# A state-space mixer with gated feed-forward: plain fp32 matmuls in place of three fp32r passes

## What was changed

Every dense product takes its fp32 operands directly: one matmul for each contraction tile. The functions that make high and low parts are gone on all engines, as are the buffers for them. The normalized input stays in one fp32 tile, and projection weights arrive by DMA in a ring of six buffers that TensorE reads directly; a buffer is refilled when both halves of its last tile are projected. The output products read the gated result and the scaled output weights in place. The spreading of the decays (L844) stays fp32r.

```diff
-def split_terms(hi, lo, xhi, xlo):
-    return ((hi, xhi), (hi, xlo), (lo, xhi))
 # prologue, SyncE
-            for n in range(AHEAD):
-                if n >= 2:
-                    sp.wait_ge(s_al, n - 1)
-                sp.dma_start(w[0][:, n % 2, :], d["wt"][n]).then_inc(s_aw[n % 2], 16)
+            for n in range(RING):
+                sp.dma_start(wring[:, n, :], d["wt"][n]).then_inc(wring_in[n], 16)
 # prologue, TensorE (dt_, router_, base_ and first_ in the same way)
-                return three(bank("dt", h), [(wt[:, k * P:(k + 1) * P], xt[:, k, h * HALF:(h + 1) * HALF])
-                                             for k in range(KT) for wt, xt in split_terms(wdth, wdtl, xnh, xnl)])
+                return sum_over(bank("dt", h), [(wdt[:, k * P:(k + 1) * P], xnT[:, k, h * HALF:(h + 1) * HALF])
+                                                for k in range(KT)])
 # mixer, SyncE
             def load_w(g, n):
-                need(sp, w_lo, g, n - 1)
-                sp.dma_start(wraw[:, n % 2, :], d["wt"][g * NT + n]).then_inc(wraw_in[n % 2][0], 16)
+                need(sp, projected, g, 2 * (n - RING + 1))
+                sp.dma_start(wring[:, n % RING, :], d["wt"][g * NT + n]).then_inc(wring_in[n % RING], 16)
 # mixer, GpSimd
-            def low(g, n):
-                need(pool, w_hi, g, n + 1)
-                did(pool.tensor_tensor(wl[:, n % 3, :], wraw[:, n % 2, :], wh[:, n % 3, :], ALU.subtract), w_lo)
-            def low_out(g, i):
...
 # mixer, TensorE
             def project(g, n, h):
-                need(pe, w_hi, g, n + 1)
-                need(pe, w_lo, g, n + 1)
+                need(pe, ring_in[n % RING], g, 16 * (n // RING + 1))
...
                 for k in range(KT):
-                    for wt, xt in split_terms(wh, wl, xnh, xnl):
-                        mm = pe.matmul(bank(h), wt[:, n % 3, k * P:(k + 1) * P], xt[:, k, sl(h)],
-                                       start=i == 0, stop=i == 3 * KT - 1)
-                        i += 1
+                    mm = pe.matmul(bank(h), wring[:, n % RING, k * P:(k + 1) * P], xnT[:, k, sl(h)],
+                                   start=k == 0, stop=k == KT - 1)
             def output(g, m, back):
-                need(pe, g_lo, g, m + 1, back)
+                need(pe, gated, g, 2 * NP - 1 + m // CH, back)
+                if m == 0:
+                    need(pe, ow_scaled, g, NP, back)
...
-                    ghi = g_high(m)[:, p * P:(p + 1) * P]
-                    for gt, wt in split_terms(ghi, g_low(p, m), ow_high(p), ow_low(p)):
-                        mm = pe.matmul(bank(OUT_BANKS[m % 4]), gt, wt, start=i == 0, stop=i == 3 * NP - 1)
-                        i += 1
+                for p in range(NP):
+                    mm = pe.matmul(bank(OUT_BANKS[m % 4]), gT[:, p, chunk(m)], ow[:, p, :],
+                                   start=p == 0, stop=p == NP - 1)
 # mixer, ScalarE: high, high_out, high_g and their calls removed
 # mixer, VectorE: low_out, low_g and their calls removed
```

More of the change, by code:

```diff
@@ L38 @@
 NT = 2 + 2 * NP
-AHEAD = 3
+RING = 6
 EPS = 1e-5
@@ L42, with prologue @@
 LORA_SCALE = 2.0
-def split_terms(hi, lo, xhi, xlo):
-    return ((hi, xhi), (hi, xlo), (lo, xhi))
[L50 to L57, removed]
+def prologue(nc, d, xnT, c, wring, wring_in, stored, cpar_early):
     with ExitStack() as ctx:
@@ L72, in prologue @@
         rstd = sb("rstd", [P, NC])
-        wdt, wdth, wdtl = sb("wdt", [P, KT * P]), sb("wdth", [P, KT * P], F32R), sb("wdtl", [P, KT * P], F32R)
+        wdt = sb("wdt", [P, KT * P])
         RA = E_ * R_ + E_
-        wra, wrah, wral = sb("wra", [P, KT * RA]), sb("wrah", [P, KT * RA], F32R), sb("wral", [P, KT * RA], F32R)
-        wb, wbh, wbl = sb("wb", [P, KT * HID]), sb("wbh", [P, KT * HID], F32R), sb("wbl", [P, KT * HID], F32R)
+        wra = sb("wra", [P, KT * RA])
+        wb = sb("wb", [P, KT * HID])
         bt = sb("bt", [P, HID])
@@ L112, in prologue @@
         s_stat, s_ve, s_rstd, s_xn = sem("stat"), sem("ve_s"), sem("rstd_s"), sem("xn")
-        s_hi, s_lo = sem("wsplit_hi"), sem("wsplit_lo")
-        s_xh, s_xl = sem("xn_hi"), sem("xn_lo")
+        s_xt = sem("xn_turned")
         s_fill = sem("p_fill")
@@ L120, in prologue @@
         s_ff, s_th, s_f2 = sem("ff_sum"), sem("ff_tanh"), sem("ff_done")
-        s_aw, s_ah, s_al = [sem("ahead_in0"), sem("ahead_in1")], sem("ahead_hi"), sem("ahead_lo")
         block = ctx.enter_context(nc.Block())
@@ L144, in made @@
             eng.wait_ge(s_fill, number[kind, i] + 1)
[L146 to L149, removed]
         @block.sync
@@ L193, in _ @@
                 pool.memset(iot[:, e:e + 1], float(e)).then_inc(s_const, 1)
-            pool.wait_ge(s_hi, 1)
-            pool.tensor_tensor(wdtl[:, :], wdt[:, :], wdth[:, :], ALU.subtract).then_inc(s_lo, 1)
             for b in range(2):
@@ L199, in _ @@
                 pool.tensor_tensor(rstd[:, hb], ve[:, hb], mhalf[:, hb], ALU.pow).then_inc(s_rstd, 1)
[L200 to L205, removed]
             pool.memset(c["tri"][:, :], 1.0).then_inc(s_const, 1)
@@ L217, in _, with sum_over @@
         def _(pe):
-            def three(out, terms):
+            def sum_over(out, terms, first=True, last=True):
                 for i, (wt, xt) in enumerate(terms):
-                    mm = pe.matmul(out, wt, xt, start=i == 0, stop=i == 3 * KT - 1)
+                    mm = pe.matmul(out, wt, xt, start=first and i == 0, stop=last and i == len(terms) - 1)
                 return mm
@@ L237, in dt_ @@
                 if h == 0:
-                    pe.wait_ge(s_lo, 1)
-                    pe.wait_ge(s_xl, NC)
-                return three(bank("dt", h), [(wt[:, k * P:(k + 1) * P], xt[:, k, h * HALF:(h + 1) * HALF])
-                                             for k in range(KT) for wt, xt in split_terms(wdth, wdtl, xnh, xnl)])
+                    pe.wait_ge(s_wd, 16)
+                    pe.wait_ge(s_xt, NC)
+                return sum_over(bank("dt", h), [(wdt[:, k * P:(k + 1) * P], xnT[:, k, h * HALF:(h + 1) * HALF])
+                                                for k in range(KT)])
             def router_(m):
                 if m == 0:
-                    pe.wait_ge(s_lo, 2)
+                    pe.wait_ge(s_wr, 16)
                 if m == 6:
                     pe.wait_ge(s_dv, 4)
-                return three(bank("router", m)[:, 0:RA], [(xt[:, k, m * P:(m + 1) * P], wt[:, k * RA:(k + 1) * RA])
-                                                          for k in range(KT)
-                                                          for wt, xt in split_terms(wrah, wral, xnh, xnl)])
+                return sum_over(bank("router", m)[:, 0:RA],
+                                [(xnT[:, k, m * P:(m + 1) * P], wra[:, k * RA:(k + 1) * RA]) for k in range(KT)])
             def base_(m):
                 if m == 0:
-                    pe.wait_ge(s_lo, 3)
+                    pe.wait_ge(s_wb, 16)
                 if m < 6:
@@ L258, in base_ @@
                     pe.wait_ge(s_ff, m - 5)
[L259 to L263, removed]
+                return sum_over(bank("base", m), [(xnT[:, k, m * P:(m + 1) * P], wb[:, k * HID:(k + 1) * HID])
+                                                  for k in range(KT)], last=False)
             def hT_(f):
@@ L291, in first_ @@
                 if h == 0:
-                    pe.wait_ge(s_al, 1)
+                    pe.wait_ge(wring_in[0], 16)
                 pe.wait_ge(s_T, 3 + h)
-                _, wh, wl = w
-                return three(bank("first", h), [(wt[:, 0, k * P:(k + 1) * P], xt[:, k, h * HALF:(h + 1) * HALF])
-                                                for k in range(KT) for wt, xt in split_terms(wh, wl, xnh, xnl)])
+                return sum_over(bank("first", h), [(wring[:, 0, k * P:(k + 1) * P],
+                                                    xnT[:, k, h * HALF:(h + 1) * HALF]) for k in range(KT)])
             steps = {"first": first_, "x": x_, "dt": dt_, "router": router_, "base": base_, "hT": hT_, "ffn": ffn_, "T": T_}
@@ L303, in _ @@
         def _(act):
[L304 to L308, removed]
             for m in range(NC):
                 made(act, "x", m)
[L311 to L314, removed]
+                act.copy(xnT[:, :, m * P:(m + 1) * P],
+                         bank("x", m).rearrange("p (k t) -> p k t", k=KT)).then_inc(s_xt, 1)
             def tanh(m):
@@ L320, in tanh @@
                 act.activation(th[:, m % 2, :], ff[:, m, :], ACT.Tanh, scale=0.5).then_inc(s_th, 1)
-            def ahead(n):
-                act.wait_ge(s_aw[n % 2], 16 * (n // 2 + 1))
-                act.copy(w[1][:, n, :], w[0][:, n % 2, :]).then_inc(s_ah, 1)
             act.wait_ge(s_par, 16)
@@ L338, in _ @@
             act.activation(ex[:, :, :], ex[:, :, :], ACT.Exp).then_inc(s_rx, 1)
-            for n in range(AHEAD):
-                ahead(n)
             for f in range(2):
@@ L375, in _ @@
```

(145 more changed lines are left out.)

## What the kernel has to compute

```python
xn = layernorm(x)
proj = xn @ in_proj_w.T                       # 512 -> 8192 gate + 8192 x + 1024 B + 1024 C + 128 dt
gate, xBC, dt = split(proj)
xBC = silu(causal_conv4(xBC) + conv_b)        # depthwise, 4 taps
hs, B, C = split(xBC)
y = ssd(hs, -exp(A_log), B, C, D, dt, dt_bias)  # chunked scan with decays, per head
g = y * silu(gate)
g = g * rsqrt(mean(g * g, over each of 8 groups) + eps) * norm_w
s = g @ out_w.T                               # 8192 -> 512
f = silu(xn @ W_base.T + b_base + top2_of_8_lora_experts(xn))
out = x + s * f
```

## The kernel as it stood

| what | value |
|---|---|
| median of 3 runs | 1935.5 us (1930.54, 1935.5, 1944.66) |
| span of the profiled execution, and its time | 1944.6 us, 1944.66 us |
| TensorE (PE) matmul busy | 1775.9 us, 91% |
| VectorE (DVE) busy | 1607.9 us, 83% |
| ScalarE (ACT) busy | 1212.5 us, 62% |
| GpSimd (POOL) busy | 1017.2 us, 52% |
| granted TensorE clock, 40 slices | 90% or more in each |
| chain that ended last, by engine | PE 41%, DVE 34%, issue 11%, ACT 8% |
| GpSimd low parts of weights (L677) | 252.0 us, 144 times |

### One profiled run, no edit

How to read it: one execution, slowest core, us unless ns; L and a number is a source line. 1 busy time by engine, 2 the same in 40 slices (tenths; PEclk the granted TensorE clock), 3 DMA queues, 4 the chain that set the end, 5 groups by cost and what they waited for, 6 DMA issues and landing times.

```text
span 1944.6 us, 33017 instructions
## 1 busy us (share of the span) xinstructions
PE 1775.9 (91%) x10240; PEld 1464.8 (75%) x10240; DVE 1607.9 (83%) x2373; ACT 1212.5 (62%) x2607; POOL 1017.2 (52%) x657
## 2 busy tenths in 40 slices
PE   6799899999899889999899898999899998999878
PEld 6577777877787777877788777887778777787767
DVE  7679996799949998599986999589995999859994
ACT  3277773777637676477746676377664677457671
POOL 2236662466605665166633666156661566426664
PEclk9999999999999999999999999999999999999999
DMA  2410100200111000100001001110011100010003
GB/s 104 130 63 23 28 23 9 77 23 28 28 54 28 23 29 21 66 23 28 24 15 71 28 23 27 33 50 28 23 27 60 28 23 29 15 66 28 28 7 130
DMA packets 45083, 76.28 MB, mean 39 GB/s; under 512 B 16736, under 2 KB 18784, under 8 KB 43744
## 3 DMA queue, kind: packets, MB, share of 16 engines
q1 hardware_dynamic: 44896, 73.97, 12.0%
HBM read 67.14 MB, written 6.82 MB: 38 GB/s over the span
## 4 chain that ended last, share of the span: by engine, by line
PE 41%; DVE 34%; issue 11%; ACT 8%; DVEq 1%; POOL 0%; ACTq 0%; DMA 0%; POOLq 0%; SPq 0%
DVE acc L1114 18%; PE ps L781 16%; PE ps L809 13%; DVE prev L1172 6%; DVE lm L1181 5%; PE ps L857 3%; PE ps L844 3%; ACT lm L975 2%; ACT zb L967 2%; PE ps L835 2%; PE ps L881 2%; PE ps L870 1%; DVE ow_r L1204 1%; DVE gT_r L1210 1%; ACT wh L948 1%
## 5 line engine op out<-in xcount | busy, mean ns | idle before, releaser
L781 PE MATMUL ps<-xnT_hi,wh 128*128 128x512 f32 x1152 | 479.3, 416 | 25.1 <-issue 13.6
L1114 DVE SCALAR_TENSOR_TENSOR acc<-raw,cpar,acc 128x1024 f32<-128x1024 f32 x216 | 419.1, 1940 | 49.1 <-ACT acc L957 44.0
L781 PE MATMUL ps<-xnT_lo,wh 128*128 128x512 f32 x1152 | 455.7, 396 | 0.0
L781 PE MATMUL ps<-xnT_hi,wl 128*128 128x512 f32 x1152 | 455.4, 395 | 0.0
L698 POOL TENSOR_TENSOR gT<-y,zb 128x512 f32<-128x512 f32 x128 | 246.0, 1922 | 299.6 <-DVE y L1197 299.6
L975 ACT ACTIVATE lm<-ps,sTg 128x128 f32<-128x128 f32 x1024 | 290.9, 374 | 111.9 <-PE ps L844 110.5
L677 POOL TENSOR_TENSOR wl<-wraw,wh 128x512 fp32r<-128x512 f32 x144 | 252.0, 1750 | 152.9 <-ACT wh L948 152.9
L962 ACT ACTIVATE th<-acc 128x1024 f32<-128x1024 f32 x80 | 84.7, 1058 | 388.8 <-DVE acc L1114 388.8
L781 PEld LDWEIGHTS ps<-xnT_hi,wh 128*128 128x128 f32 x1152 | 220.3, 191 | 81.0 <-issue 27.8
L683 POOL TENSOR_TENSOR xdl<-xdt,sTg 128x512 f32<-128x512 f32 x128 | 137.4, 1073 | 266.4 <-DVE xdt L1153 266.4
L781 PEld LDWEIGHTS ps<-xnT_hi,wl 128*128 128x128 f32 x1152 | 219.8, 191 | 50.7
(11 more groups left out here) (220 smaller groups left out, 3309.9 us busy)
## 6 DMA issues: line engine op xcount, KB each, us to landing
wraw<-wt_in SPq DMA_DIRECT2D x147, 256.0 KB, 2.6
ow<-owt_in SPq DMA_DIRECT2D x8, 2048.0 KB, 7.4
xin<-x_in SPq DMA_DIRECT2D x8, 256.0 KB, 4.9
ffn_factor<-ff SPq DMA_DIRECT2D x8, 256.0 KB, 4.6
xc<-ffn_factor SPq DMA_DIRECT2D x8, 256.0 KB, 2.9
xc<-x_in SPq DMA_DIRECT2D x8, 256.0 KB, 3.0
out<-th SPq DMA_DIRECT2D x8, 256.0 KB, 2.0
token_scalars<-sT SPq DMA_DIRECT2D x1, 1536.0 KB, 5.7
```

The source lines that it names most:

```text
L781: mm = pe.matmul(bank(h), wt[:, n % 3, k * P:(k + 1) * P], xt[:, k, sl(h)], start=i == 0, stop=i == 3 * KT - 1)
L1114: did(dve.scalar_tensor_tensor(acc[:, :], raw[:, K - 1 - k:K - 1 - k + L], par[:, K - 1 - k:K - k], acc[:, :], ALU.mult, ALU.add), conv)
```

## Forecast, written ahead of the run

It took TensorE as the most loaded engine, with about 2.4 us to spare per iteration and almost none at boundaries. Iterations +38, boundaries +115 and first group and last outputs about 13 gave 1935.5 + 166, about 2102 us, range 2065 to 2138.

## On the chip

Change in run time: +6.1%.

The changed kernel takes 2056.43 us in the median of four runs (2055.96 to 2062.2), against 1938.74 us before (four runs): a ratio of 1.0612, with a 95% interval of 1.058 to 1.0645. It is slower by about 118 us. On the chip of the first three experiments three of seven runs of the kernel before took 1897 to 1904 us, and the ratios given there go by these, while its other four took 1942 to 1952 us, much as all its runs elsewhere did (1930 to 1950 us).

The account below looks back on a forecast made before the run.

Parts of the forecast that it names:

- the price of the work: Projections and outputs: plain 0.88 us against 0.69 to 0.70; halves +204 us, outputs +86 us, some 290 us on TensorE.
- the boundary: Between groups: ten or twelve halves and eight outputs, +19 us less 2 to 3 of saved waits; seven times 16.5, +115 us.
- the first group and the end: First group and last outputs: together about 13 us added, with nothing from the prologue.
- the inner iteration: Mixer's inner iteration: from 21.2 us to about 22.0, +0.8 in 48 iterations, +38 us.
- 18.75 + 2.8 = 21.6, with small waits about 22.0 us, +0.8 in 48 iterations: Inner iteration: TensorE's 18.75 us busy plus 2.8 for four plain halves, then small waits; +38 us in all.
- Four halves: Inner iteration: four projection halves, each from 2.77 to about 3.48 us, add 2.8 us to TensorE.
- the 1.68 us of waiting for VectorE: Inner iteration: TensorE's 1.68 us wait for VectorE should be absorbed, as VectorE gains room without the splitting.
- The strongest way to the other side: Plain products well under the prologue's price and VectorE setting the pace: about 1855 us; faster was given 0.02.
- Its other half: Inner iterations: VectorE, freed of the splitting, sets the pace near 19.7 us, with boundaries unchanged.

Follow-up runs that it names:

- the first three experiments: Kernel after with three fp32r passes, no splitting: 1811.26 us; kernel before with plain products, splitting kept: 2094.62 us; kernel after with three-pass outputs alone: 1965.08 us.

## Review

### Why the prediction had the direction right and the size too large

The forecast was 2102 us within 2065 to 2138 us; the kernel took 2056.4 us. It is slower, as forecast, by 118 us and not by 166.

**The main cause.** Plain fp32 products need more of TensorE than three fp32r passes, and TensorE sets the pace of the changed kernel: 98% busy, 92% of the chain. A contraction tile of 128x512 takes 0.86 us plain and 0.68 to 0.70 us in three passes. The two halves of the change were timed apart, on a chip where the kernel before took near 1901 us in three runs and 1941.7 us in the median of seven. With the splitting gone but three passes kept, the kernel took 1811.3 us. With plain products and the splitting kept it took 2094.6 us. With both, the change, 2056.4 us (2056.8 us when repeated). So taking the splitting away is worth 90 to 130 us while products are three passes, by the runs of the kernel before that it is held against, and only 38 us once they are plain; plain products cost 153 to 193 us with the splitting and 245 us without it. The loss outweighs the gain because with plain products an engine that the splitting hardly burdens, TensorE, is the limit.

**Right: the price of the work.** The prediction read 0.88 us for a plain product from six in the prologue and 0.69 to 0.70 us for three passes from the chain. It added 290 us to TensorE's work. The trace after shows 0.86 us, so that a projection half costs 3.44 us (3.48 forecast) and an output 6.87 us (6.95 forecast), together 277 us more than three passes at 2.77 and 5.56 us. TensorE's busy time rose by 241 us only (1775.9 to 2016.7); against the run with three passes and no splitting (1730.0 us busy) it is 287 us, so in the kernel before the three passes were busy for longer than alone; how much of that are drains ahead of waits, and how much a lower clock, was not traced. The Trainium skill says on its page "FP8 and Floating Point Precision" ("TensorE Precision Notes") that true fp32 makes four passes through the array; this case agrees nearly, with two records and 0.86 us for a plain product against 0.227 us (21.77/96) for one fp32r pass, a ratio of 3.8.

**Right: the boundary.** For each of the seven boundaries between groups, where the output products run, it forecast 16.5 us more, since TensorE had no slack there. The group period grew by 15.65 us in the mean, and outside its last six iterations a group grew by 16.1 us. With three passes put back in the output products alone, the kernel took 1965.1 us: 91.4 us less, for 91.5 us of TensorE's work taken away. For the first group and the end it gave 13 us; 6.3 were measured, all of them in the last group and behind it.

**Wrong: the inner iteration.** The step that failed is "18.75 + 2.8 = 21.6, with small waits about 22.0 us, +0.8 in 48 iterations". A full iteration (the third of a group and later) went from 21.2 to 21.1 us, and the last six of a group from 127.1 us in the mean to 126.6, where 4.8 us more were forecast. Over eight groups that is some 40 of the 50 us by which the forecast of 166 us lies above the 116 us between the two traced executions; the boundaries are about 3 more and the end 6. The terms in the forecast of 22.0 us that were too large:

- TensorE's busy time was taken for its work. The 18.75 us are from an iteration in which TensorE waits, and the last records ahead of a wait count with their drain: two matmuls of L844, the spreading of the decays, last 0.62 us there and take 0.46 us in a dense row. With the splitting gone and three passes kept, the first iteration of a group was all TensorE in the chain, and took 18.48 us. That is 0.27 us less. The chain of the kernel before already shows the like, the first iteration of a group, all TensorE, in 18.52 us from one turning of x (L835) to the next:

```profile
810.27 0.44 PE ps L835 x4
...
828.79 0.44 PE ps L835 x4
```

- Four halves add 21.20 - 18.48 = 2.7 us in such a first iteration, and not 2.8: about 0.1 us.
- The remaining 0.45 us were waits that were put on top without a row for them. In the changed kernel there are none: TensorE was busy 21.10 of 21.10 us. They do come where the splitting stays: with plain products and the splitting kept, a full iteration took 21.77 us, with ScalarE's rounding of weights on the chain. So most of the forecast's +0.8 us is what an iteration costs when only that half of the change is made.

These come to 0.8 us, for an iteration of 21.20 us; in the later ones, of 21.10 us, the first half takes 3.43 us and not 3.53.

So the prediction sized the gain from the splitting too low in the iteration. It said that the 1.68 us of waiting for VectorE would be absorbed, and still left waits in the sum. The loop through VectorE's convolution and combining, which held a full iteration before at 21.2 us, allows 19.2 us without the splitting (in the run with three passes and no splitting), so nothing but TensorE was left to set the 21.10.

**How the splitting lengthened the loop.** Apart from the instructions that it added, VectorE's others were longer beside it. Convolution passes of the kernel before:

```profile
L1114 DVE SCALAR_TENSOR_TENSOR acc<-raw,cpar,acc 128x1024 f32<-128x1024 f32 x216 | 419.1, 1940 | 49.1 <-ACT acc L957 44.0
```

and of the kernel after:

```profile
L941 DVE SCALAR_TENSOR_TENSOR acc<-raw,cpar,acc 128x1024 f32<-128x1024 f32 x216 | 352.9, 1634 | 64.5 <-ACT acc L826 59.0
```

The same instruction took 1940 ns in the mean before and 1634 after; with the splitting kept and plain products it took 1905, without the splitting and with three passes 1656. So its length follows the splitting, and not the matmuls. The Trainium skill's page "SBUF — State Buffer" ("SBUF: two separate sides") says that a VectorE instruction with two SBUF inputs and a GpSimd instruction that reads SBUF contend for one pair of ports, and that the later one waits until the other's instruction has ended. The trace agrees in direction. None of the passes that ran with GpSimd idle throughout took more than 1.29 us (25 of 216 before, 99 of 216 after), and each of those over 2 us (143 before, 73 after) had GpSimd busy beside it for over 45% of its length. So the length goes with GpSimd's work beside the pass; that the ports are the reason is argued and not shown.

**The strongest way to the other side** was that plain products run well under the price that the prologue shows. They run at 0.86 us against the 0.88 read there, so this did not happen. Its other half, iterations that VectorE sets near 19.7 us, came out only with three passes kept: 19.2 us.

### What to carry to other kernels

Price an exchange of matmul kinds by the pace of a dense run of them in the chain, and not by the mean of a record: here the mean is 602 ns where the pace is 430 ns. When work is added to an engine that is almost full, its new time is its dense work alone, and waits go in only if a row shows another loop that is still longer. Of two halves of a change, one that adds to the limiting engine and one that relieves the others, time each alone: here the half that relieved the others was worth 90 to 130 us alone and 38 us behind the other.

### What the runs showed of the hardware that was not expected

Behind the gap at the turn of the group's loop, TensorE runs slow for some microseconds in most turns. Timeline of TensorE after (start, length, work, [idle before]):

```profile
766.91 5.39 PE L661 MATMUL ps<-xnT,wring 128*128 128x512 f32 x8 [2.00 <-issue]
...
774.25 3.60 PE L661 MATMUL ps<-xnT,wring 128*128 128x512 f32 x8
```

After 2.00 us of idling, the first projection half takes 5.39 us; the same half just behind it takes 3.60 us with its drain. In the 13.0 us from 764.9 us the granted clock was 0.87 in the mean, and 1.00 in the stretches around it, so part of it ran at the lower level of 1.2 GHz. Five of the six such turns of the kernel after look like this (5.30 to 5.39 us); at the sixth, at 1505.70 us, the half took 3.69 us behind a gap of 2.08 us, with a granted clock of 1.00. So a gap of this length is not always followed by the lower clock, and that the gap is the cause was not tried.

Before, of the twelve passes behind a gap of 2.41 us the first six started 0.23 to 0.34 us apart, and the later ones 0.43 us. One such turn costs 1.95 us after (5.39 against 3.44) and about 1.7 us before, so it explains next to nothing of the difference. The kernel before was also granted the lower clock inside iterations, and less clock in all: 0.978 of full speed against 0.993 over the span. One iteration with such a stretch (0.83 from 910 to 920 us) took 22.15 us and the next 20.63, together 0.4 us more than two of 21.19.
